# Sixteen-head double attention with a small expert layer: batch loop written out, first k placement on ACT's queue, side jobs and GpSimd's order moved

**Profiler page.** How to read it: one execution, slowest core, us unless ns; L and a number is a source line. 1 busy time by engine, 2 the same in 40 slices (tenths; PEclk the granted TensorE clock), 3 DMA queues, 4 the chain that set the end, 5 groups by cost and what they waited for, 6 DMA issues and landing times.

```text
span 2028.7 us, 43912 instructions
## 1 busy us (share of the span) xinstructions
PE 1837.6 (91%) x10244; PEld 551.9 (27%) x10244; DVE 1642.4 (81%) x2805; ACT 1441.1 (71%) x3095; POOL 1129.9 (56%) x1695
## 2 busy tenths in 40 slices
PE   4888899999999999999999999999999999999964
PEld 1122222322222232222223232232223223222221
DVE  4999898979889897988989898888989798897110
ACT  1377677877777778777777777777777777777622
POOL 2253538476564837557483755648374664747244
PEclk9999999999999999999999999999999999999978
DMA  3112221212112221212222121222212121220100
GB/s 101 48 52 81 59 76 58 76 55 82 55 56 77 59 77 49 84 55 59 74 59 78 51 82 54 67 67 57 78 57 77 54 70 63 57 76 29 44 24 5
DMA packets 120255, 125.89 MB, mean 62 GB/s; under 512 B 35196, under 2 KB 86780, under 8 KB 119932
## 3 DMA queue, kind: packets, MB, share of 16 engines
q1 hardware_dynamic: 120072, 124.18, 20.2%
HBM read 29.11 MB, written 22.02 MB: 25 GB/s over the span
## 4 chain that ended last, share of the span: by engine, by line
PE 60%; DVE 20%; issue 10%; SPq 4%; ACT 3%; POOL 1%; DMA 1%; DVEq 1%; ACTq 0%; POOLq 0%
PE score_ps L551 16%; PE o_ps L586 15%; DVE negmax L851 14%; PE side_ps L658 12%; PE side_ps L645 6%; PE side_ps L627 3%; SPq L429 2%; SPq L431 2%; PE shift_ps L566 2%; PE side_ps L615 2%; PE side_ps L650 1%; PE side_ps L631 1%; DVE weights L859 1%; ACT weights L694 1%; PE side_ps L640 1%
## 5 line engine op out<-in xcount | busy, mean ns | idle before, releaser
L851 DVE TENSOR_REDUCE negmax<-score_ps 128x1 f32<-128x512 f32 x2048 | 1302.5, 682 | 215.5 <-PE score_ps L551 202.4
L694 ACT ACTIVATE weights<-shift_ps 128x512 f32<-128x512 f32 x2048 | 1120.3, 603 | 328.3 <-PE shift_ps L566 296.4
L551 PE MATMUL score_ps<-kt,qt 48*128 48x512 bf16 x2048 | 678.1, 396 | 94.8 <-DVE negmax L851 78.1
L566 PE MATMUL shift_ps<-qt,kt 51*128 51x512 bf16 x2048 | 671.4, 390 | 2.5 <-ACT weights L694 1.8
L586 PE MATMUL o_ps<-weights,vt 128*32 128x512 f32 x4096 | 556.6, 616 | 0.0
L1048 POOL TENSOR_SCALAR weights<-weights 128x2048 f32<-128x2048 f32 x192 | 364.3, 1897 | 225.9 <-ACT weights L694 213.1
L551 PEld LDWEIGHTS score_ps<-kt,qt 48*128 48x128 bf16 x2048 | 147.1, 94 | 886.6 <-DVE negmax L851 791.2
L658 PE MATMUL side_ps<-w_sb,hidden 128*128 128x512 f32 x512 | 255.2, 621 | 22.5 <-ACT spread L728 14.0
L728 ACT ACTIVATE spread<-side_ps,gate 128x128 f32<-128x128 f32 x512 | 159.5, 372 | 153.5 <-PE side_ps L658 153.5
L566 PEld LDWEIGHTS shift_ps<-qt,kt 51*128 51x128 bf16 x2048 | 152.1, 94 | 50.1 <-ACT weights L694 37.7
L645 PE MATMUL side_ps<-x1T,w_up_sb 128*128 128x512 f32 x256 | 152.4, 679 | 11.3 <-DVE hidden L896 5.6
(11 more groups left out here) (108 smaller groups left out, 1387.7 us busy)
## 6 DMA issues: line engine op xcount, KB each, us to landing
qt<-q_parts SPq DMA_DIRECT2D x768, 32.0 KB
kt<-k_parts SPq DMA_DIRECT2D x768, 32.0 KB
o_rows<-o_sb SPq DMA_DIRECT2D x64, 256.0 KB, 2.0
swung<-turned SPq DMA_DIRECT2D x64, 128.0 KB, 2.4
heads_raw<-o_rows SPq DMA_DIRECT2D x64, 128.0 KB
inv_wide<-inv_rows SPq DMA_DIRECT2D x32, 256.0 KB, 3.2
x_in<-in_x_dram SPq DMA_DIRECT2D x16, 256.0 KB, 2.9
xn_mid<-xn_new SPq DMA_DIRECT2D x16, 256.0 KB, 3.0
```

The costliest lines, as they stand in the source:

```text
L551: pe.matmul(score_ps[:, score_bank(a, t), :], qt[a][row:row + HROWS, slot, 128 * tile:128 * tile + 128], kt[a][row:row + HROWS, slot, :], ...
L566: pe.matmul(shift_ps[:, shift_bank(a, t), :], kt[a][row:row + HROWS + MROWS, slot, 128 * tile:128 * tile + 128], qt[a][row:row + HROWS + M ...
L694: act.activation(weights[:, i % 8, tile, :], shift_ps[:, shift_bank(a, t), :], ACT.Exp, scale=SCALE).then_inc(weighed, 1)
L851: dve.tensor_reduce(negmax[:, i // 8, tile, i % 8:i % 8 + 1], score_ps[:, score_bank(a, t), :], AX.X, ALU.max, negate=True).then_inc(max_t ...
```

**Old kernel.**

- time, median of 3: 2034.52 us (2024.22 to 2035.41)
- profiled execution: 2030.97 us, span 2028.7 us, mean granted clock 0.971
- PE busy: 1837.6 us (91%), 10244 matmuls
- DVE busy: 1642.4 us (81%)
- ACT busy: 1441.1 us (71%)
- GpSimd (POOL) busy: 1129.9 us (56%)
- DMA engines: 20.2% of 16 engines' span; instruction queues 1.29 MB and 0.43 MB
- chain that ended last: PE 60%, DVE 20%, issue 10%, SPq 4%, ACT 3%

**Task.**

```python
xn = layernorm(x)
# attention 1 ("plain"): 16 heads of width 8
q, k, v = split(xn @ Wqkv.T)
s = q @ k.T / sqrt(8)
a = exp(clip(s - max(s), -50, 50)); a = a / (sum(a) + 1e-6)
y_plain = (a @ v) @ Wout.T
# attention 2 ("rope"): 16 heads of width 8
q, k, v = rope(xn @ Wq), rope(xn @ Wk_c @ Wk), xn @ Wv_c @ Wv
y_rope = (softmax(q @ k.T / sqrt(8)) @ v) @ Wo
# expert layer
x1 = rmsnorm(xn + y_rope, norm1_w)
shared = swiglu(x1 @ W_shared_in) @ W_shared_out
w = top-2 of 8 experts' probabilities within the chosen group of 4, else 0
h = swiglu(x1 @ W1_shared)
routed = sum over e of (h @ W2_experts[e]) * w[:, e]
out = x + y_plain + rmsnorm(x1 + shared + routed, norm2_w)
```

**Patch.** All batches from -1 to 18 are written out; no batch runs in a loop. For the first batch, the plain k parts are placed by transfers that ACT issues, while SP goes on placing q. Some side jobs are moved by one to three units, exp5 and exp6 change places, and GpSimd's fixed order is rearranged.

```diff
--- before.py
+++ after.py
@@ -60,12 +60,12 @@
 DEN = 8 * S // 128
 
 
-EVEN = [("v0", [1]), ("x1T", [3]), ("max_rope1", [5]), ("v1", [9]), ("gates", [12]), ("up0", [13]), ("down0", [18]),
+EVEN = [("v0", [1]), ("x1T", [3]), ("max_rope1", [5]), ("v1", [9]), ("gates", [11]), ("up0", [13]), ("down0", [18]),
         ("up1", [21]), ("down1", [26]), ("up2", [28]), ("down2", [33]), ("up3", [36]), ("down3", [41]),
         ("shared_out", [45]), ("max_plain0", [49]), ("y_plain", [53])]
-ODD = [("xnT", [0]), ("q_plain", [4]), ("k_plain", [8]), ("max_plain1", [11]), ("exp0", [14]), ("exp1", [17]),
-       ("exp2", [21]), ("exp3", [25]), ("exp4", [29]), ("exp6", [33]), ("exp5", [37]), ("y_rope", [40]),
-       ("exp7", [46]), ("max_rope0", [49]), ("q_rope", [53]), ("k_rope", [56])]
+ODD = [("xnT", [0]), ("q_plain", [4]), ("k_plain", [9]), ("max_plain1", [11]), ("exp0", [14]), ("exp1", [17]),
+       ("exp2", [21]), ("exp3", [26]), ("exp4", [29]), ("exp5", [33]), ("exp6", [37]), ("y_rope", [40]),
+       ("exp7", [46]), ("max_rope0", [49]), ("q_rope", [53]), ("k_rope", [57])]
 TABLE = {"even": EVEN, "odd": ODD}
 
 LAG = {"x1T": -2, "gates": -2, "max_rope1": -1, "y_plain": -1, "max_plain0": 0, "shared_out": -2, "v0": 0, "v1": 0,
@@ -73,10 +73,10 @@
 O_LAG = {"o_plain1": -1, "o_rope0": -1, "o_rope1": -1, "o_plain0": 0}
 LAG |= {f"exp{n}": -2 for n in range(8)}
 LAG |= {f"{w}{n}": -2 for n in range(4) for w in ("up", "down")}
-AT = {"merge": 40, "invert": 28, "hi0": 6, "hi1": 7, "mid0": 11, "mid1": 16, "copy1": 18, "copy0": 52, "z": 33,
-      "shares": 34, "top": 25, "square_x1": 44, "scale_x1": 50, "square_out": 7, "scale_out": 15, "stats": 40,
-      "moments": 53, "norm": 59, "act_x1T": 0, "act_max_rope1": 1, "act_up": 1, "act_max_plain0": 1, "act_v": 1,
-      "act_max_plain1": 1, "act_xnT": 1, "act_q_plain": 1, "act_q_plain_2": 3, "act_k_plain": 0,
+AT = {"merge": 40, "invert": 28, "hi0": 8, "hi1": 11, "mid0": 11, "mid1": 18, "copy1": 18, "copy0": 52, "z": 32,
+      "shares": 36, "top": 28, "square_x1": 44, "scale_x1": 53, "square_out": 7, "scale_out": 16, "stats": 40,
+      "moments": 49, "norm": 59, "act_x1T": 0, "act_max_rope1": 1, "act_up": 1, "act_max_plain0": 1, "act_v": 1,
+      "act_max_plain1": 0, "act_xnT": 1, "act_q_plain": 1, "act_q_plain_2": 3, "act_k_plain": 0,
       "act_k_plain_2": 3, "act_exp": 0, "act_max_rope0": 0, "dve_gates": 0, "dve_up": 2, "dve_down": 1,
       "dve_y_plain": 2, "dve_shared_out": 0, "dve_q_plain": 2, "dve_k_plain": 1, "dve_y_rope": 3, "dve_job": 1,
       "act_exp_gap": 1}
@@ -381,17 +381,18 @@
         def all_steps(eng, even, odd, after_first=None):
 
 
-            for b in range(-1, FIRST_LOOP):
+            for b in range(-1, B + 3):
                 even(b)
                 odd(b)
                 if b == -1 and after_first:
                     after_first()
-            with eng.Fori(FIRST_LOOP, LAST_LOOP + 1) as b:
-                even(b)
-                odd(b)
-            for b in range(LAST_LOOP + 1, B + 3):
-                even(b)
-                odd(b)
+
+        def place_term(eng, a, gh, t, ab, is_q):
+
+            row, c = HALF * ab + 8 * t, 2 * gh + ab
+            to, parts, part = (qt, q_parts, Q_PART) if is_q else (kt, k_parts, K_PART)
+            eng.dma_start(to[a][row:row + 8, 4 * gh:4 * gh + 4, :],
+                          parts[a][c:128:4, part[t], :]).then_inc(qk_landed[a][gh], 16)
 
         block = ctx.enter_context(nc.Block())
 
@@ -425,11 +426,9 @@
                     hold(shifted, cnt(b, lag - 1, 2 * UNIT, UNIT * a + UNIT // 2 * (gh + 1)))
                 for t in range(TERMS):
                     for ab in range(2):
-                        row, c = HALF * ab + 8 * t, 2 * gh + ab
-                        sp.dma_start(qt[a][row:row + 8, 4 * gh:4 * gh + 4, :],
-                                     q_parts[a][c:128:4, Q_PART[t], :]).then_inc(qk_landed[a][gh], 16)
-                        sp.dma_start(kt[a][row:row + 8, 4 * gh:4 * gh + 4, :],
-                                     k_parts[a][c:128:4, K_PART[t], :]).then_inc(qk_landed[a][gh], 16)
+                        place_term(sp, a, gh, t, ab, True)
+                        if not (b + lag == 0 and a == PLAIN):
+                            place_term(sp, a, gh, t, ab, False)
 
             def place_max(b, job):
 
@@ -817,6 +816,13 @@
                         copy_max(b, "max_rope0")
                     if t == AT["copy0"]:
                         copy_o(b, "o_plain0")
+                    if t == UNIT - 1 and b == -1:
+                        for gh in range(2):
+                            for term in range(TERMS):
+                                if gh == 0 and term in (0, 2, 5):
+                                    act.wait_ge((hi_done, mid_done, lo_done)[K_PART[term]][PLAIN], 2)
+                                for ab in range(2):
+                                    place_term(act, PLAIN, gh, term, ab, False)
 
             act.wait_ge(loaded_first, 16 * len(FIRST_LOADS))
             for n in range(3):
@@ -1173,21 +1179,21 @@
                     pool.tensor_tensor(ln_rstd[:, :], ln_var[:, :], minus_half[:, :], ALU.pow).then_inc(rstd_done, 1)
 
             def even(b):
+                split_max(b, "max_rope1")
                 turn(b, 0)
-                split_max(b, "max_rope1")
+                square_out(b)
                 turn(b, 1)
-                square_out(b)
                 rope_less_first(b, 0, q_rest, q_parts)
                 root(b, -3, 1)
                 rope_less_first(b, 1, k_rest, k_parts)
                 finish(b)
                 router(b, True)
+                third(b, 0, ROPE, 0, q_rest, q_parts)
                 third(b, 0, ROPE, 1, k_rest, k_parts)
-                third(b, 0, ROPE, 0, q_rest, q_parts)
                 split_max(b, "max_plain0")
                 place_v(b, PLAIN)
+                router(b, False)
                 divide(b, PLAIN)
-                router(b, False)
                 spread_of_x(b)
 
             def odd(b):
@@ -1195,29 +1201,29 @@
                 split_max(b, "max_plain1")
                 clip(b, 1)
                 clip(b, 2)
-                third(b, 1, PLAIN, 1, k_rest, k_parts)
                 third(b, 1, PLAIN, 0, q_rest, q_parts)
                 mix(b, 0)
+                third(b, 1, PLAIN, 1, k_rest, k_parts)
                 mix(b, 1)
                 clip(b, 4)
                 clip(b, 5)
                 mix(b, 2)
                 mix(b, 3)
+                mix(b, 4)
                 clip(b, 6)
-                mix(b, 4)
+                clip(b, 8)
                 divide(b, ROPE)
-                clip(b, 8)
                 mix(b, 5)
                 split_max(b, "max_rope0")
                 square_x1(b)
+                clip(b, 9)
+                root(b, -1, 0)
+                place_v(b, ROPE)
                 clip(b, 10)
-                root(b, -1, 0)
-                clip(b, 9)
                 mix(b, 6)
-                place_v(b, ROPE)
                 mix(b, 7)
+                norm_weight(b, x1, 0, -1, x1_done)
                 clip(b, 12)
-                norm_weight(b, x1, 0, -1, x1_done)
                 clip(b, 13)
                 clip(b, 14)
```

**Outcome.** Change in run time: -2.5%.

| | before | after |
|---|---|---|
| time, median | 2030.69 us (4 runs, 2024.22 to 2035.41) | 1978.90 us (4 runs, 1975.59 to 1987.53) |
| ratio after/before, 95% interval | | 0.9754 [0.9708, 0.9799] |
| span of the profiled execution | 2028.7 us | 1977.9 us |
| instructions in the trace | 43912 | 33942 |
| mean granted clock | 0.971 | 0.980 |

The changed kernel is faster by 51.8 us, 2.5%.

A forecast was written before the change was run, and what follows sets the result against it. PE and DVE together were taken to bound the loop's twelve passes, and SP's placements the start. The sum was 2034.5 - 7.5 (start) - 17 (loop) - 1 (side jobs) = 2009 us, 80% range 1982 to 2029.

The forecast's parts named there:

- The moved side jobs: Side jobs shifted in the batches: about -1 us, since they fix single late results and may make others.
- The start: Before the first score: ACT takes twelve of SP's 24 placements, so the first score comes 7.5 us earlier, all on the path.
- Cost of the loop in a batch: Twelve loop passes: register arithmetic, branches and register waits, about half of 3.0 us each; 1.4 us x 12 = 17 us saved.
- The rival: Twelve batches: longer code arrives late, PE waits 2 us more in each, no loop gain, 2051 us; chance of slower 0.08.

**Why the prediction was right in direction and too small in size.**

The main cause of the 51.8 us is the hardware loop over the batches: it cost 28 us in its twelve batches, and 19 us of them lie at the boundaries between batches, where the loop returns. The kernel before with the loop written out and nothing else changed took 2004.0 us beside 2033.9 us, ratio 0.9839 [0.9797, 0.9882]. The changed kernel with the loop put back took 1999.9 us, ratio to the kernel before 0.9835 [0.9815, 0.9856], and the changed kernel as it is 1978.9 us, ratio 0.9754 [0.9708, 0.9799]. Either way the traces show 2.3 to 2.4 us in each of twelve batches; in the second pair the drain behind the last batch, 7.7 us shorter with the loop for a reason that is open, hides a part of it. The moved side jobs with GpSimd's new order brought another 14 us in these batches, and the start 7 us. Two terms of the prediction's sum were too small, the loop's and that of the side jobs.

- **The start.** The prediction had the first score 7.5 us earlier, since ACT takes twelve of the 24 placements that SP issued. It came 7.3 us earlier (29.51 against 36.81 us). With these placements given back to SP it came 6.5 us later again, and that difference was still whole at the fourth batch. So the mechanism was right, and that the number came within 0.2 us is in part luck: ACT's queue gave 6.5 us, since SP's placements came every 0.75 us beside ACT's instead of every 0.65 us, and 0.8 us came from the rest of the change, as SP's first placement started at 18.58 instead of 19.39 us.

- **Cost of the loop in a batch.** The prediction compared a batch in the loop (117.2 us) with the last written-out one (114.2 us), and put half of the difference down to the work that the last norm adds only from the next batch on; it kept 1.4 us for the loop (half of 3.0 would be 1.5). That halving failed. With the loop written out, an undisturbed batch that has this work took 114.17 us, and batch 2, which hasn't, 113.88 us: the work costs 0.3 us, and the loop 2.4 us. The term was 12 x 1.4 = 17 us and measured 28.7 us in the twelve batches. The full difference of 3.0 us in the trace of before was nearer to the answer, and the discount was a guess that had no row behind it.

- **What in the loop costs it.** The prediction named register arithmetic, branches and waits against registers, without parting them. 1.7 us are lost in one place: from the last maximum of a batch to the first of the next there are 2.48 us inside the loop and 0.75 us when it is written out. DVE and ACT get their next instruction 2.8 to 3.1 us and 2.4 to 3.1 us behind the branch, PE, GpSimd and SP within 0.31 us. With only DVE and ACT written out, and the loop kept on the other three engines, the boundary fell to 0.84 us where the clock stayed up. With a loop over two batches in a pass, the boundary inside the pass was 0.76 us, the one at the return 3.4 to 5.6 us, and PE, GpSimd and SP, whose passes had doubled to 3214, 584 and 510 records, got their next instruction late as well, by 2.5 to 5.4 us; that kernel took 2048.0 us, ratio 1.0078 [1.0051, 1.0104]. The Trainium skill, "Runtime: NRT & Kernel Launch", section "Instruction fetch mechanics", has the rule that fits: a branch back to instructions that are no longer held must fetch them. That the stall is such a fetch is taken from that page; the runs show where it comes and that it grows with the length of the body. The 512 instructions that the page says an engine other than PE holds don't mark the limit here, as 364 records on DVE and 428 on ACT already cost it.

- **The rest of the loop's cost**, 0.7 us in a batch, is spread from the first to the last maximum. It stayed when DVE and ACT alone were written out, so it comes from the loop on PE, GpSimd or SP. Register operations ahead of each wait may be the cause; that is argued and not shown.

- **The moved side jobs.** The prediction gave them 1 us in all. Between the kernel with only the loop written out and the changed kernel they make, together with GpSimd's new order, 1.17 us in each batch, 14 us in the twelve; between the kernel before and the changed kernel with its loop kept 1.27 us. This is the second term that was mis-sized. A part of the reason lay in rows that the prediction did not weigh: at the end of a batch DVE is behind, and the projection of k at unit 56 waits for DVE's rotation of q (the 0.68 and 0.52 us of idle time at that projection; at unit 57 0.47 us are left). Behind it PE gets one score in 0.6 us. The timeline of PE in the kernel before, at the end of batch 3:

```profile
464.55 0.39 PE L551 MATMUL score_ps<-kt,qt 48*128 48x512 bf16 x1
464.55 0.39 PE L566 MATMUL shift_ps<-qt,kt 51*128 51x512 bf16 x1
465.76 0.39 PE L551 MATMUL score_ps<-kt,qt 48*128 48x512 bf16 x1 [0.83 <-DVE negmax L851]
...
466.96 0.39 PE L551 MATMUL score_ps<-kt,qt 48*128 48x512 bf16 x1
467.04 0.38 PE L566 MATMUL shift_ps<-qt,kt 51*128 51x512 bf16 x1
467.36 1.94 PE L586 MATMUL o_ps<-weights,vt 128*32 128x512 f32 x8
469.23 0.60 PE L551 MATMUL score_ps<-kt,qt 48*128 48x512 bf16 x1
```

and the stretches there (from:to and length, then busy us of PE, PEld, DVE, ACT and POOL, granted clock, DMA share, GB/s):

```profile
464.00:467.00 3.00, 1.91 (x15) 0.49 (x7) 3.00 (x6) 2.16 (x5) 2.88 (x2) 1.00 0.57 135
467.00:468.50 1.50, 1.50 (x10) 0.33 (x10) 1.50 (x3) 1.06 (x2) 1.42 (x2) 0.62 0.45 105
468.50:470.00 1.50, 1.50 (x8) 0.13 (x4) 0.20 (x1) 0.00 (x0) 1.42 (x2) 0.50 0.15 44
```

  PE is busy for 1.91 of 3.00 us, then the granted clock falls to 0.50, the 1.2 GHz level, and the same eight matmuls take 1.94 instead of 1.07 us. In the kernel before 54 score and shift matmuls of the twelve batches ran so, with the loop alone written out 20, in the changed kernel none. The same place in the changed kernel:

```profile
453.00:456.00 3.00, 1.80 (x14) 0.35 (x12) 3.00 (x6) 2.24 (x4) 2.84 (x3) 1.00 0.39 87
456.00:457.50 1.50, 1.49 (x11) 0.89 (x8) 1.43 (x3) 0.92 (x2) 1.35 (x3) 1.00 0.15 45
```

  The busy share of one such stretch doesn't tell the two apart (1.80 against 1.91 us, and the clock stays up here), so what exactly keeps the clock up is open. With the one entry for k put back from unit 57 to 56 the kernel took 1987.4 us, 8.5 us more; its ratio to the kernel before, 0.9789 [0.9771, 0.9806], overlaps that of the changed kernel, so the time alone doesn't show a loss. In its trace slow matmuls are back at the end of two batches. At this place, in batches 2 to 14, each of the five kernels with the entry at 56 has some, and none of the three with it at 57 has any. Slow matmuls in the middle of a batch (nine in batch 4) came at 57 too, with k placed by SP, and are not due to the entry. Of the 14 us about 8 are shorter undisturbed batches (114.17 to 113.49 us) and the rest are stretches at the lower clock that no longer occur. The entry for k makes 0.16 us of these 0.68 us; which of the other entries, or GpSimd's order, makes the rest was not tried.

- **The rival.** The fear was that the longer code comes late and costs PE 2 us in each batch. The opposite holds: it is in the loop that instructions come late, behind each return. Written out, an undisturbed boundary takes 0.75 us.

**What to carry to other kernels.**

A hardware loop around a tuned pipeline can cost at its return: look at the idle time of each engine right behind the branch, and when the view blames an engine that had been done for long, look for control instructions. Count the instructions of a pass for each engine; here SP and GpSimd (256 to 294 records) and PE (1608) went round in 0.3 us or less, DVE and ACT (364 and 428) got nothing new for about 3 us, and a body of twice the length made it worse and not better. When two periods of the same work differ, the whole difference is the first estimate; take off only what a row prices. And compare more than one trace before stretches at the lower clock are put down to an edit: nine slow matmuls in the middle of batch 4 stood in one kernel with the edit and in one without it.

**What the runs showed of the hardware.**

- The cost of going round a loop depends on the length of the engine's own stream. With 256 to 294 records in a pass (SP, GpSimd) and with 1608 on PE it was 0.13 to 0.31 us; with 364 on DVE and 428 on ACT 2.4 to 3.1 us; with 510 to 854 on SP, GpSimd, DVE and ACT 2.5 to 4.6 us; with 3214 on PE the branch itself lasted 3.5 to 5.4 us.
- Two queues that issue at once slow each other: SP's placements came every 0.75 us beside ACT's and every 0.65 us alone.
- The trace has 9,970 instructions less (43912 to 33942): some 11,400 register operations and branches are gone, and some 1,450 semaphore instructions came in. At most 0.7 us a batch can be put down to the register operations.
